# First stage of a MetaFormer layer: earlier constants, spread maxima and splits, etr on ScalarE, block sums on VectorE

## What was changed

The constants that TensorE needs first (ua and the identity) get a semaphore of their own, `c0`, and TensorE starts batch 0 on it and on x; the column sums of ua are taken after batch 0's transposes, in another PSUM bank. ScalarE issues a Tanh at its start. In a step, half of the products with ua come after the last transposes; in batch 0 the products for batch 1 come last but for `replicate`. The maxima of Vs^T are taken two a batch in batches 1 to 4, the splits start at batch 6 and are placed one at a time between other work, in batches 6 to 14. The sums of blocks are VectorE's instead of GpSimd's. `etr` is made by one ScalarE activation instead of two VectorE operations. Loads of x wait on `q` instead of `tr`. The loop of one pass over batches 12 and 13 is written out, so that no loop is left in the stage.

```diff
+                V0 = 6
-                    if not isinstance(i, int) or i < 3 or i > 2 * VT + 3:
+                    if not isinstance(i, int) or i < V0 or i > V0 + 2 * VT:
@@ batch_steps
-                    for d in range(1, VT + 2):
-                        step(2 * d, 0, 2 * d - 1, d)
-                        step(2 * d + 1, 1, 2 * d, d)
-                    with eng.Fori(VT + 2, B // 2 - 1) as d:
+                    for d in range(1, B // 2 - 1):
@@ sync
-                                sp.wait_ge(s["tr"], 4 * i + 4)
+                                sp.wait_ge(s["q"], i + 1)
@@ vector
-                        dve.wait_ge(s["c"], 16 * 12)
+                        dve.wait_ge(s["c"], 16 * 10)
-                        dve.wait_ge(s["uas"], 1)
-                        nc.vector.tensor_scalar(uas[:, :], p_s[0:HC, 0:18], float(N), None, ALU.mult).then_inc(s["uasc"], 1)
+                        def v_combine(i, n):        # was GpSimd's, after x_low
+                            t, u = divmod(i - V0, 2)
...
+                            if u == 1 and n == 1:
+                                dve.wait_ge(s["vc"], 4 * t + 2)
+                                nc.vector.tensor_tensor(v_part(t, V_T2), v_part(t, V_B22), v_part(t, V_T1),
+                                                        ALU.subtract).then_inc(s["vc"], 1)
@@ vector, step
-                            def split_then_y():
-                                for t, f in v_now(i):
+                            def split(n):
+                                for t, f in v_now(i)[n:n + 1]:
                                     v_low(t, f)
-                                y_low(p, 0)
+                            def greatest(t):
+                                if isinstance(i, int) and 1 <= i <= NT // 2:
+                                    vs_max(2 * i - 2 + t)
+                            if isinstance(i, int) and (i + 1 - V0) % 2:
+                                v_combine(i + 1, 0)
...
-                            if second:
-                                vs_max(0, 4)
...
+                            greatest(0)
+                            split(0)
                             y_low(p, 2)
...
-                            dve.wait_ge(s["erc"], i + 1)
-                            nc.vector.tensor_scalar(et[:, :], eex[:, :], erc[:, 0:1], None, ALU.mult).then_inc(s["et"], 1)
-                            dve.wait_ge(s["et"], i + 1)
-                            wait(dve, s["erep"], i)
-                            nc.vector.tensor_copy(etr[:, :, :, :].rearrange("p h t f -> p (h t) f"),
-                                                  et[:, :].unsqueeze(2).broadcast_to([T, T, F])).then_inc(s["etr"], 1)
@@ scalar, step
+                            act.wait_ge(s["erc"], i + 1)
+                            wait(act, s["erep"], i)
+                            nc.scalar.activation(etr[:, :, :, :].rearrange("p h t f -> p (h t) f"),
+                                                 eex[:, :].unsqueeze(2).broadcast_to([T, T, F]), ACT.Copy,
+                                                 scale=erc[:, 0:1]).then_inc(s["etr"], 1)
                             lr_high(p, 0)
...
-                        act.wait_ge(s["pA"], 10)
+                        act.wait_ge(s_rootc, 4)
+                        nc.scalar.activation(turn[:, :], eight[0:HC, :], ACT.Tanh)
@@ tensor
-                                u_products(i, par, 1)
+                                u_products(i, par, 1, 0, NT // 2)
                                 transposes(i, par, 2)
                                 transposes(i, par, 3)
+                                u_products(i, par, 1, NT // 2, NT)
+                                if p is None:
+                                    ua_sums()
...
-                        pe.wait_ge(s_rootc, 7)
-                        pe.wait_ge(s["c"], 16 * 12)
-                        for t in range(NT):
-                            last = nc.tensor.matmul(p_s[0:HC, 0:18], ones[:, 0:HC], ua[:, t, :], start=(t == 0), stop=(t == NT - 1))
-                        last.then_inc(s["uas"], 1)
-                        pe.wait_ge(s["uasc"], 1)
-                        pe.wait_ge(s["pA"], 10)
+                        pe.wait_ge(s["c0"], 32)
                         pe.wait_ge(s_x[0], 16)
                         u_products(0, 0, 0)
```

More of the change, by code:

```diff
@@ L194, in metaformer_program @@
                 erc = sb("erc", [T, 1])
-                et = sb("et", [T, T])
                 etr = sb("etr", [T, 2, HT, F])
@@ L211, in metaformer_program @@
                 names = ("c uas uasc aA allA pA vs vmax aB allB pB w chmax wmax aC gd allC pC vh vl vc cp nmean sq newt rs nmr v q qt qs dg rg rgs "
-                         "prod zt tanh sg el emx eex erc et etr erep er kf klf kh kl klh kll tr xth xtl lr lrh lrl lrst y yh yl").split()
+                         "prod zt tanh sg el emx eex erc c0 etr erep er kf klf kh kl klh kll tr xth xtl lr lrh lrl lrst y yh yl").split()
                 s = {n: sem("s1_" + n) for n in names}
@@ L224, in v_now @@
                 def v_now(i):
-                    if not isinstance(i, int) or i < 3 or i > 2 * VT + 3:
+                    if not isinstance(i, int) or i < V0 or i > V0 + 2 * VT:
                         return []
-                    t, u = divmod(i - 3, 2)
+                    t, u = divmod(i - V0, 2)
                     parts = [(t - 1, V_T4)] if u == 0 and t else []
@@ L250, in _ @@
                         sp.dma_start(xf[:, 0], x_b[0]).then_inc(s_x[0], 16)
-                        sp.dma_start(ua[:, :, :], a["ua"].rearrange("(t p) c -> p t c", p=P)).then_inc(s["c"], 16)
-                        for dst, src in ((ident, "ident"), (lrm, "lrm"), (sel_t, "sel_t"), (sel_u3, "sel_u3"), (sel_f, "sel_f"),
+                        sp.dma_start(ua[:, :, :], a["ua"].rearrange("(t p) c -> p t c", p=P)).then_inc(s["c0"], 16)
+                        sp.dma_start(ident[:, :], a["ident"]).then_inc(s["c0"], 16)
+                        for dst, src in ((lrm, "lrm"), (sel_t, "sel_t"), (sel_u3, "sel_u3"), (sel_f, "sel_f"),
                                          (thr, "thr"), (w2r, "w2r"), (w3r, "w3r"), (iw, "iw"), (be, "be"), (vet, "vet")):
@@ L326, in _, with all_reduce_vs @@
                         x_low(1, 1)
[L327 to L347, removed]
+                        def all_reduce_vs():
+                            pool.wait_ge(s["aB"], 1)
+                            nc.gpsimd.partition_all_reduce(am_all[:, VS:VS + 1], amax[:, VS:VS + 1], P, ABSMAX).then_inc(s["allB"], 1)
                         def load_w(d):
@@ L351, in load_w @@
                             pool.dma_start(wstage[:, :], a["wt"].rearrange("(t p) o -> t p o", p=P)[d + 1]).then_inc(s["w"], 16)
-                        for d in range(1, VT + 2):
+                        for d in range(1, B // 2 - 1):
                             for par in range(2):
+                                if 2 * d + par == V0 - 1:
+                                    all_reduce_vs()
                                 x_low(2 * d + par, par)
[L356 to L361, removed]
                             load_w(d)
@@ L438, in w_max, with vs_max @@
                                                     apply_absolute_value=True).then_inc(s["wmax"], 1)
[L440 to L446, removed]
+                        def vs_max(t):
+                            dve.wait_ge(s["vs"], 16)
+                            nc.vector.tensor_reduce(vmax[:, t:t + 1], vstage[:, t, :], AX.X, ALU.max,
+                                                    apply_absolute_value=True).then_inc(s["vmax"], 1)
                         def vs_reduce():
@@ L463, in v_low @@
                                                            ALU.mult, ALU.subtract).then_inc(s["vl"], 1)
+                        def v_combine(i, n):
+                            t, u = divmod(i - V0, 2)
+                            if i < V0 or i > V0 + 2 * VT:
+                                return
+                            if u == 0 and n == 0 and t:
+                                dve.wait_ge(s["vl"], 7 * t - 1)
+                                nc.vector.tensor_tensor(v_part(t - 1, V_T4), v_part(t - 1, V_B21), v_part(t - 1, V_T2),
+                                                        ALU.subtract).then_inc(s["vc"], 1)
+                            if u == 0 and n == 1 and t < VT:
+                                dve.wait_ge(s["vmax"], NT)
+                                wait(dve, s["vc"], 4 * t)
+                                wait(dve, s["vl"], 7 * t - 1)
+                                nc.vector.tensor_tensor(v_part(t, V_T3), v_part(t, V_B22), v_part(t, V_T1),
+                                                        ALU.subtract).then_inc(s["vc"], 1)
+                            if u == 1 and n == 0:
+                                dve.wait_ge(s["vc"], 4 * t + 1)
+                                nc.vector.tensor_tensor(v_part(t, V_T1), v_part(t, V_T1), v_part(t, V_B11),
```

(76 more changed lines are left out.)

## The computation

```python
# x (B=16, N=1024, T=12, F=16); K=3
xn = (x - mean_N(x)) / sqrt(var_N(x) + 1e-6)              # norm over the 1024 nodes
E  = softmax(Ve @ sigmoid(lhs_t @ rhs_t + be), axis=1)      # 12 x 12 for each batch
x_tat = xn @ E                                            # over time
prod_s = lhs_s @ rhs_s                                    # 1024 x 1024 for each batch
S  = softmax(Vs @ sigmoid(prod_s + bs), axis=1)
rhs_c = einsum('kij,bij,bift->kbjft', cheb, S, x_tat)
x  = x + relu(einsum('kbjft,kfo->bjot', rhs_c, Theta))
t  = tokens(x)
t  = t + base(ln(t)) + lora(ln(t), top 2 of 10 experts)     # feed-forward part
```

## The kernel as it stood

| | |
|---|---|
| median of 3 runs | 2983.54 us (2962.24 to 2998.61) |
| profiled execution | 2980.22 us, span 2978.4 us, granted clock 0.966 |
| busy share of the span | PE 94%, DVE 69%, POOL 61%, ACT 50% |
| first and last `er` of the first stage | 37.8 and 454.6 us |
| granted clock, 60 to 160, 160 to 330, 330 to 455 us | 0.95, 0.70, 1.00 |
| PE busy in the same stretches | 81.5 of 100, 154.7 of 170, 113.3 of 125 us |
| DVE busy in the same stretches | 80.0, 111.6, 93.9 us |

### Profiler output for the unedited kernel

One profiled execution on the slowest core, in us unless ns is written; L12 is line 12 of the kernel. 1 busy time (PEld: TensorE's weight loads), 2 busy tenths in 40 slices (PEclk: granted clock), 3 DMA queues, 4 the chain that ended last, 5 costly groups with the idle time before them and its releaser, 6 DMA issues. The chain is left out here.

```text
span 2978.4 us, 62195 instructions
## 1 busy us (share of the span) xinstructions
PE 2808.6 (94%) x21448; PEld 1920.8 (64%) x21448; DVE 2069.5 (69%) x3348; ACT 1489.6 (50%) x2064; POOL 1805.7 (61%) x1548
## 2 busy tenths in 40 slices
PE   6889996999999999999999999999999999968999
PEld 4656663666676666666677667666676667745665
DVE  4776774777776776777677777767776777769662
ACT  3654563555555555555555545545555555523221
POOL 2322322677677766777677767767676777744553
PEclk9986897999999999999999999999999999979999
DMA  4443445545455554545455554545455454453331
GB/s 159 164 149 129 156 175 179 175 142 178 153 162 162 152 173 135 176 141 178 135 176 164 153 169 140 174 132 182 144 178 160 147 173 142 126 152 98 112 98 54
DMA packets 571757, 450.20 MB, mean 151 GB/s; under 512 B 25046, under 2 KB 514646, under 8 KB 571422
## 3 DMA queue, kind: packets, MB, share of 16 engines
q1 hardware_dynamic: 569102, 437.20, 47.6%
q0 software_dynamic: 2320, 8.76, 0.8%
HBM read 376.67 MB, written 69.21 MB: 150 GB/s over the span
## 5 line engine op out<-in xcount | busy, mean ns | idle before, releaser
L1301 PE MATMUL p_l<-vt_split,sig 128*128 128x512 f16 x5376 | 1224.7, 382 | 20.3 <-issue 12.0
L1301 PEld LDWEIGHTS p_l<-vt_split,sig 128*128 128x128 f16 x5376 | 519.2, 98 | 591.8 <-issue 32.7
L990 POOL TENSOR_TENSOR sig<-z,sig 128x512 f16<-128x512 f32 x384 | 561.5, 1483 | 552.7 <-ACT sig L1188 537.1
L1323 PE MATMUL p_d<-y_split,p_split 128*128 128x192 f16 x9216 | 794.5, 246 | 8.0 <-DVE p_split L1065 8.0
L1323 PEld LDWEIGHTS p_d<-y_split,p_split 128*128 128x128 f16 x9216 | 765.8, 98 | 25.1 <-DVE p_split L1065 8.9
L1061 DVE SCALAR_TENSOR_TENSOR p_k<-cheb_tile,fac,p_c 128x1024 f32<-128x1024 f32 x384 | 479.0, 1275 | 321.7 <-PE p_c L1310 319.4
L1065 DVE TENSOR_TENSOR p_split<-p_k,p_split 128x1024 f16<-128x1024 f32 x384 | 564.0, 1469 | 4.6 <-ACT p_split L1198 3.4
L1198 ACT ACTIVATE p_split<-p_k 128x1024 f16<-128x1024 f32 x384 | 403.6, 1053 | 267.2 <-DVE p_k L1061 258.6
L1176 ACT ACTIVATE z<-z 128x1024 f32<-128x1024 f32 x128 | 134.3, 1050 | 377.3 <-DVE z L1052 377.3
L726 PE MATMUL p_y<-kx,xt 96*128 96x288 f16 x1536 | 238.2, 316 | 37.0 <-DVE yt L423 33.1
L1188 ACT ACTIVATE sig<-z 128x512 f16<-128x512 f32 x384 | 219.8, 619 | 101.6 <-POOL z L1001 94.8
(11 more groups left out here) (218 smaller groups left out, 3256.5 us busy)
## 6 DMA issues: line engine op xcount, KB each, us to landing
cheb_tile<-in_cheb SPq DMA_DIRECT2D x384, 512.0 KB, 4.8
bs_tile<-in_bs SPq DMA_DIRECT2D x128, 512.0 KB, 3.9
y_scratch<-yt SPq DMA_DIRECT2D x128, 288.0 KB, 2.1
y_split<-y_scratch SPq DMA_DIRECT2D x128, 288.0 KB, 5.1
xf<-in_x SPq DMA_DIRECT2D x16, 768.0 KB, 6.1
cheb_rows<-in_cheb SPq DMA_DIRECT2D x24, 512.0 KB, 4.5
x_res<-in_x SPq DMA_DIRECT2D x128, 96.0 KB, 2.1
x_scratch<-hold SPq DMA_DIRECT2D x128, 96.0 KB, 2.0
```

The costliest lines, as they stand in the source:

```text
L990: nc.gpsimd.tensor_tensor(sig[:, par, f, 1], src, sig[:, par, f, 0], ALU.subtract).then_inc(s_lo, 1)
L1301: last = nc.tensor.matmul(p_l[:, bank], sig[:, par, f, w, t * P:(t + 1) * P], vt[:, v, x, t], start=(start and t == 0 and w == 0 and x == ...
L1323: last = nc.tensor.matmul(p_d[:, j % 2, 0:C], pkx[:, w, k, t], yx[:, bp, t, m, k * C:(k + 1) * C], start=(t == 0 and k == 0 and w == 0 and ...
```

## A guess before measuring

TensorE was taken to bound the kernel over its span, the change acting only in the first stage (about 475 of 2978 us). Start 9, batch 1 6 and steady batches 8 summed to 23 us: 2983.5 to about 2960 us, range 2936 to 2986.

## Measured

The kernel now needs 2.7% less time.

| | before | changed |
|---|---|---|
| median | 2987.06 us (2962.24 to 2998.61, 4 runs) | 2900.47 us (2898.87 to 2908.88, 4 runs) |
| ratio | | 0.9727, 95% interval 0.9661 to 0.9792 |
| profiled execution: span, granted clock | 2978.4 us, 0.966 | 2897.6 us, 0.984 |
| first and last `er` | 37.8 and 454.6 us | 27.8 and 379.3 us |

The account below looks back on a forecast made before the run.

Parts of the forecast that it names:

- The step that failed: First stage, 160 to 330 us: TensorE busy 155 of 170 us at clock 0.70, so hardly any gain from a shorter chain.
- The eight at full clock: Steady batches of the first stage at full clock: 1 us a batch on eight batches, 8 us net.
- The start and batch 0: Kernel start and batch 0: earlier first products 6 us, next batch's sums moved behind 2 us, table load 1 us; together 9 us.
- Batch 1: Batch 1, VectorE's chain: eight maxima, 9.2 us, cut to two a batch over batches 1 to 4; 6 us net gain.
- etr: Steady batches: etr costs VectorE 1.0 and 1.1 us, ScalarE some 0.4 us; about 1.5 us leaves the chain.
- The block sums: Steady batches: sixteen sums on VectorE at 0.6 to 0.75 us each, a cost of 10 to 12 us in eight batches.
- The other side: First stage: low clock for longer and block sums delaying PSUM release eat the gain twice over; 3000 us, still within 2%.
- Later stages: Stages after the first: they keep their time, no gain counted.

## Review

### Why the prediction was wrong

The forecast was 2960 us, a gain of 23 us; measured were 2900 us, a gain of 87. It had the direction, and about a quarter of the size.

The main cause of the outcome is the place of the splits of Vs^T. In the kernel before, three or four of them (0.7 us each) stood in a row on VectorE, and their high halves in a row on ScalarE, ahead of the first y tile of a batch (one of eight tiles of the projected x, which pass through two PSUM buffers), so that TensorE waited up to 2.7 us for a PSUM buffer, and in batches 5 to 10 its granted clock fell five times from 2.4 to 1.2 GHz (mean 0.73), each time within 3 us of the end of such a wait. With the splits placed one at a time on both engines and nothing else changed, the kernel took 2943 us against 2994 on the same chip. Moving the block sums (the differences of blocks of Vs^T) from GpSimd to VectorE as well gave 2925 us against 2991 on another chip, and batches 5 to 10 went from 193.0 us at a clock of 0.73 to 145.3 us at 0.99; the full change has 144.0 us. The sums alone gave only 12 us (ratio 0.9952), and putting the splits back in a row in the changed kernel cost 25 us. How much of the wait is the row on ScalarE and how much the one on VectorE was not separated.

- **The step that failed**: "From 160 to 330 us TensorE is busy 155 of 170 us at a granted clock of 0.70, and takes hardly anything from a shorter chain." The row was read as a limit that the change could not touch. It was a consequence: TensorE was "busy" because it ran at half speed after a stop of its own. The stop is to be seen one level deeper, in the 10 us before the first fall (busy 3.62 and 3.10 of 5 us) and in the wait for the y buffers (16.2 us in six batches, against 1.9 after). So the six batches at the low clock, batches 5 to 10, were put at nothing and gave 49.0 us. The eight at full clock (2 to 4 and 11 to 15), forecast at 8 us, gave 7.6 (7.3 + 0.3); the two parts are unlike because splits moved from batches 3 and 4 to batches 12 to 14, but for like work a batch did get about 1 us shorter (23.2 to 22.2 us without splits, 25.0 to about 24.0 with them). The forecast named the place of the splits nowhere in its sum.
- **The start and batch 0**, forecast at 9 us, gave 10.0: TensorE's first product began 7.5 us earlier, and the product behind the next batch's sums 10.1 us earlier; ScalarE's table load of 1.28 us moved from 17.9 to 0.75 us. This step held.
- **Batch 1**, forecast at 6 us net for taking six of eight maxima out of VectorE's chain there, gave 8.8. The chain was not all of it: the maxima stood in two rows of four, TensorE waited 1.65 us behind the first, its clock fell within 2 us, and it waited 4.7 us behind the second; the batch had a clock of 0.85, and 1.00 after the change. The forecast had no term for that, and how the 8.8 us divide was not measured. Two maxima a batch hid nearly whole in batches 2 to 4, which take 22.2 us each, as much as batch 14 (22.1), which has none of them and one split.
- **etr**, forecast to take 1.5 us off VectorE's chain with some 0.4 us on ScalarE: it took 0.44 us there, and with `etr` back on VectorE batches 2 to 4 took 69.3 in place of 66.5 us, 0.9 us each. The kernel as a whole then took 2911 us, with the clock kept. The mechanism was right, the size 0.9 and not 1.5 us. The 1.0 and 1.1 us that VectorE had spent were mostly time held: beside GpSimd's operations the two took up to 2.10 and 1.28 us in the kernel before, and where they ran freely 0.22 and 0.25 us.
- **The block sums** on VectorE, counted as 10 to 12 us of cost, had the wrong sign. They are dearer than estimated, 18.8 us of VectorE (eight at 0.69 us, and eight beside GpSimd's work for x at 1.45 and 1.88), yet they stand at the end of its step, where it had waited for `er`; and they no longer block VectorE's short operations at the start of the next batch from GpSimd's side. With the sums put back on GpSimd the changed kernel took 2916 us in place of 2900, and batches 6 to 14 took 17 us more at a clock of 0.91 in place of 0.98.
- **The other side** (a denser first stage gets the low clock for longer) did not come: in batches 5 to 10 the denser stage had a clock of 0.98 in place of 0.73.
- **Later stages** were to keep their time. From the last `er` to the end the changed kernel took 5.4 us less, which is within what kernels with the same later stages differ by (2515 to 2527 us).

The wait that the sums filled, in groups by form (96 to 375 us): ten batches of the kernel before, then twelve of the changed kernel.

```profile
L468 DVE COPY er<-p_e 96x32 f32<-96x32 f32 x10 | 1.9, 188 | 10.2 <-PE p_e L746 10.1
```

```profile
L464 DVE COPY er<-p_e 96x32 f32<-96x32 f32 x12 | 2.2, 180 | 0.5 <-PE p_e L765 0.4
```

VectorE's idle time ahead of `er` went from 10.2 us to 0.5 us.

The Trainium skill, page "TensorE: Matmul & The Clock Gate", section "A second HAM failure mode: psum-queue depth-cycling", tells of a kernel whose TensorE idles briefly between groups of matmuls as it goes round its PSUM banks, and whose clock therefore swings between its two levels. The traces here agree: waits of 1.9 to 2.7 us for the y buffers, then 0.50.

Still open: how much of the 12 us of the sums alone is the clock; what the order of the transposes gives by itself, which was not tried; and why the same row of splits left the clock alone in batches 3 and 4 of the kernel before (waits of 2.05 and 1.23 us there, 1.90 in the batch in which it fell). The size of that wait alone does not decide it: with only the sums moved to VectorE, the clock fell in batch 3 at a wait of 1.51 us and stayed in batch 4 at one of 1.78.

### What to carry to other kernels

A granted clock well under 1 in one stretch is a question, not a limit: look at what TensorE waited for just before each fall, and expect a change that removes that wait to give back the low clock too, which here was about three times the wait itself (35 us for 12 us less waiting, with the splits alone). Work that is filled into a chain belongs one piece at a time between the operations that free the consumer's buffers, not in one row ahead of the first. Before a side operation is left on GpSimd because that engine is idle, look at what VectorE does at the same moment.

### What the runs showed of the hardware that was not expected

A short VectorE operation can be held for as long as a GpSimd operation lasts: two `klf` operations (small products at the start of a batch) took 2.12 us beside GpSimd's work for x and a block sum, 0.40 us without, and each ended 0.05 us after one of GpSimd's operations (171.08 after 171.03, 172.30 after 172.25). It goes the same way round with the sums on VectorE: the two forms that fall on GpSimd's work for x took 1.88 and 1.45 us, the other two 0.69 and 0.68. The Trainium skill, page "SBUF — State Buffer", section "SBUF: two separate sides", says that VectorE and GpSimd share a pair of ports under an exclusive lock, which a VectorE operation in a two-port mode or with two SBUF inputs, or a GpSimd operation, holds for its whole instruction, whichever starts first; the ends at 172.30 and 172.25 us agree with that.

Stops of about 2 us in a batch of 25 cost more through the clock than in themselves: with 12 us less waiting for y buffers in six batches (16.2 to 4.2), splits one at a time took 35 us off them, although 10.5 us of new waits came in.
